# One-core post-norm layer: exponentials per head on ScalarE, residual on TensorE, a split tail group and more late buffers

## The chip, the cores and the metric

The kernel runs on one core of a Trainium2 chip. The core has five engines, each with its own in-order instruction stream: TensorE (PE, with its weight loads shown apart as PEld), VectorE (DVE), ScalarE (ACT), GpSimd (POOL) and SyncE (SP, used here only to start transfers). They wait for each other through semaphores that the kernel sets by hand. The metric is device time in microseconds; the profile adds the span of one profiled execution.

## The reference

The input x has 4096 tokens of 256 numbers. Two parts follow each other, each with a residual and a layer norm behind it.

```python
q = (x @ Wq + bq).reshape(B, T, 16, 16)
k, v = split((x @ Wdown + bdown) @ Wup + bup)           # 16 heads of 16
att = softmax(einsum('bthd,btgd->bthg', q, k) / 4)      # over the 16 heads g of the same token
x = layernorm(x + einsum('bthg,btgd->bthd', att, v).reshape(B, T, 256) @ Wout + bout)
topk_val, topk_idx = top_k(softmax(x @ Wg.T), 2)        # 8 experts, 2 per token, values normalised
out = sum over the 2 experts of  value * ((a * sigmoid(b)) @ Wo + bo),  a, b = split(x @ W1[e].T + b1[e])
x = layernorm(x + out)
```

Attention is between the 16 heads of one token, so tokens are independent until they are sorted by expert.

## The kernel before

Tokens lie on the 128 partitions, so there are 32 tiles of 128 tokens. Three stages run one after the other.

**First stage, slots.** `slots` unrolls 41 slots; slot s = 8m + j. In every slot each engine runs its own function `slot`, and `tile_of(m, j, lag, ...)` says which tile it serves: tile s - lag - 2. So one slot holds work for tiles of different age. In slot s the engines do the following, in this order.

- PE: the scores of tile s-3 (16 accumulating matmuls `ps_s <- sprod, eye`, line 474, which show as 32 instructions), the transposes of the attention output of tile s-5 (`ps_t <- onorm`, line 484), the latent of tile s, q and kv of tile s-1, then `ps_y` for tile s-5 (lines 519 and 520).
- ACT: layer-norm sums of tile s-6 (lines 626 to 634), in every fourth slot the exponentials of the gate (`gexp`, line 639), copies of `ot`, `lat`, then the attention exponentials of tile s-3 (line 661, one instruction of 256 columns), then the copies of q and kv of tile s-1, then `x1` of tile s-6 (line 688), and in every fourth slot a cast of an expert's weights (line 694).
- POOL: the products `sprod` of tile s-2 (line 806), `rstd` of tile s-6 (line 816), the low halves of the expert weights (line 820), and then the indirect DMAs that send a tile's rows to their expert's place in `routed_x`: `send_first` and `send_second` (line 772). In the slots up to the 39th, slot s sends tile s-11 first and tile s-12 second; the last four tiles are all sent in slot 39.
- DVE: the residual `res` of tile s-6 (line 931), `lraw` (line 935), in every fourth slot (s mod 4 = 2) the routing of a group of four tiles, whose last tile is s-7 (lines 940 to 1048, interleaved with the rest), `zsum` and `vprod` of tile s-4 (lines 966, 974), `smax` and `sdiff` of tile s-3 (lines 997, 1007), `osum` (line 1029) and `onorm` (line 1054) of tile s-4.

The routing of a group has two waits for other engines in it: `gz` needs `gexp` from ACT and stands ahead of `zsum` and `vprod` on DVE; `pos8` needs counts from PE. Its last step writes `posi`, the row numbers that the sends use. `slots` ends with slot 40; routing of the last group (tiles 28 to 31) falls into slot 38.

**Second stage, blocks.** After the last group DVE works out a table of 71 blocks of 128 rows, each of one expert. SP loads a block's rows (`xrow`), ACT and POOL split them into two bf16 parts (`x_hi`, line 716; `x_lo`, line 849), PE transposes them (line 555), ACT copies the result (line 710), and PE runs two halves of six matmuls (line 569) with weights whose expert number PE loads into a register with `value_load` (line 560). DVE adds biases (1107, 1109) and multiplies (1114); POOL sends the rows to `routed_g`. In PE's slot the transposes of block b+1 stand ahead of both halves of block b.

**Third stage, late tiles.** For each tile SP gathers two rows per token (`yg`), POOL adds them (`mixed_g`, line 871), PE transposes the sum (line 584), ACT and DVE split it (`gt_hi` line 735, `gt_lo` line 1163), PE multiplies with Wo (line 596), DVE adds the residual (1133) and takes the statistics (1150, 1138); for each group of four, POOL takes `rstd3` (877), DVE `shift3` (1156), ACT the norm (742). `mixed_g`, `gt_hi`, `gt_lo`, `gt_bank` and `wo_bank` have two buffers each; `yg` has eight.

## Time and profile before

| | us |
|---|---|
| median of 3 runs | 759.22 (757.54 to 759.63) |
| profiled execution | 759.44 |
| its span | 757.6 |
| busy: PE, DVE, POOL, ACT | 632.5, 602.8, 537.5, 295.7 |

The span is what the trace covers, from its first to its last instruction; the profiled execution's own time is 1.84 us longer. A busy share over the whole span mixes the three stages, which have different limits, so the stages are read apart.

### The profile page before, as it was taken

The page shows a single profiled execution, that of the slowest core. Times are in us where ns is not written, and L with a number is a line of the kernel's source. Part 1 is how long each engine was busy: PE and PEld are TensorE (multiplying, and loading weights), DVE is VectorE, ACT ScalarE, POOL GpSimd, SP SyncE. Part 2 cuts the span into 40 slices and gives each one's busy share as a digit, 9 for nine tenths or more (in the row PEclk, how much of TensorE's full clock was granted, in tenths as well). Part 3 has the DMA queues.
Part 4 walks back from the last instruction along what each step waited for, and adds up shares of the span by engine and source line. Part 5 has one row for each costly group of instructions (what it writes and reads, how often), then busy time and mean ns, then how long its engine had stood idle before and what let it go on. Part 6 is the DMA issues. An engine that isn't in the chain of part 4 may idle for free.

```text
span 757.6 us, 12457 instructions
## 1 busy us (share of the span) xinstructions
PE 632.5 (83%) x3357; PEld 448.6 (59%) x3380; DVE 602.8 (80%) x1002; ACT 295.7 (39%) x746; POOL 537.5 (71%) x461
## 2 busy tenths in 40 slices
PE   5899979989799897999972209999999999948884
PEld 3688868868677686878751104444444444427773
DVE  1299999999999999999999406787778787736884
ACT  3015343434344343434322314544454454413544
POOL 3887959899898988989861635566566666637772
PEclk9899989999999999999995559999999999978998
DMA  7210201302213112121013532434434434349952
GB/s 216 63 55 29 69 29 35 113 28 72 83 43 98 42 49 98 50 91 43 28 43 148 217 102 77 140 123 129 133 127 141 133 127 145 121 182 388 320 195 84
DMA packets 48306, 83.57 MB, mean 110 GB/s; under 512 B 6606, under 2 KB 30926, under 8 KB 47215
## 3 DMA queue, kind: packets, MB, share of 16 engines
q1 hardware_dynamic: 33038, 45.71, 19.2%
q0 software_dynamic: 8816, 27.21, 10.2%
q10 hardware_dynamic: 6384, 9.84, 3.7%
q8 instruction: 31, 0.51, 0.3%
q14 instruction: 37, 0.30, 0.1%
HBM read 49.50 MB, written 33.24 MB: 109 GB/s over the span
## 4 chain that ended last, share of the span: by engine, by line
PE 53%; POOL 18%; issue 17%; DVE 7%; DMA 2%; ACT 2%; POOLq 0%; SPq 0%; DVEq 0%; ACTq 0%
PE ps_s L474 14%; POOL sprod L806 10%; POOL routed_x L772 5%; PE ps_kv L569 4%; PE ps_t L569 4%; PE ps_q L569 4%; PE ps_p L569 4%; PE ps_s L569 4%; PE ps_y L569 4%; PE ps_s L596 3%; PE ps_o L555 2%; POOL w_lo L820 2%; DVE ps_o L1029 2%; PE ps_q L502 1%; PE ps_t L596 1%
## 5 line engine op out<-in xcount | busy, mean ns | idle before, releaser
L474 PE MATMUL ps_s<-sprod,eye 128*128 128x256 f32 x1024 | 239.7, 394 | 16.3 <-POOL sprod L806 12.6
L806 POOL TENSOR_TENSOR sprod<-qt,kv 128x4096 f32<-128x4096 f32 x32 | 229.4, 7171 | 26.0 <-ACT qt L668 14.2
L474 PEld LDWEIGHTS ps_s<-sprod,eye 128*128 128x128 f32 x1024 | 200.5, 198 | 51.5 <-POOL sprod L806 15.6
L974 DVE TENSOR_TENSOR vprod<-ps_p,kv 128x4096 f32<-128x4096 f32 x32 | 141.3, 4416 | 0.0
L1029 DVE TENSOR_REDUCE ps_o<-vprod 128x256 f32<-128x4096 f32 x32 | 141.3, 4417 | 0.0
L849 POOL TENSOR_TENSOR w_raw<-kv,w_raw 128x256 bf16<-128x256 f32 x71 | 47.1, 663 | 68.4 <-ACT w_raw L716 68.4
L859 POOL DMA_INDIRECT routed_g<-vprod,row_id x71 | 71.3, 1005 | 26.3 <-issue 19.4
L772 POOL DMA_INDIRECT routed_x<-x,posi x64 | 64.3, 1005 | 33.6 <-POOL x L784 20.2
L871 POOL TENSOR_TENSOR w_raw<-sprod 128x512 f32<-128x512 f32 x32 | 40.7, 1272 | 22.4 <-PE ps_q L584 8.9
L626 ACT ACTIVATE junk<-res 128x256 f32<-128x256 f32 x32 | 13.3, 417 | 96.9 <-DVE res L931 96.9
L555 PE MATMUL ps_o<-eye_b,w_raw 128*128 128x128 bf16 x284 | 27.8, 221 | 19.3 <-POOL w_raw L849 18.0
L710 ACT COPY xtok<-ps_o 128x512 bf16<-128x512 bf16 x71 | 41.4, 583 | 6.1 <-PE ps_o L555 4.5
L555 PEld LDWEIGHTS ps_o<-eye_b,w_raw 128*128 128x128 bf16 x284 | 21.4, 99 | 37.2 <-issue 18.9
L661 ACT ACTIVATE ps_p<-sdiff 128x256 f32<-128x256 f32 x32 | 12.4, 388 | 70.6 <-DVE sdiff L1007 70.3
L519 PE MATMUL ps_y<-wout,ot 128*128 128x264 f32 x128 | 36.1, 405 | 4.2 <-ACT ot L647 4.2
L1107 DVE TENSOR_TENSOR ps_kv<-ps_kv,sprod 128x512 f32<-128x512 f32 x24 | 16.7, 695 | 27.0 <-PE ps_kv L569 25.7
L519 PEld LDWEIGHTS ps_y<-wout,ot 128*128 128x128 f32 x128 | 24.8, 197 | 21.4 <-issue 13.5
L716 ACT CAST w_raw<-kv 128x256 bf16<-128x256 f32 x71 | 29.2, 411 | 18.7 <-DMA kv<-routed_x 18.5
L820 POOL TENSOR_TENSOR w_lo<-w_raw,w_hi 128x512 bf16<-128x512 f32 x32 | 36.3, 1151 | 0.0
L502 PE MATMUL ps_q<-wq,xt 128*128 128x264 f32 x128 | 34.7, 395 | 0.0
L647 ACT COPY ot<-ps_t 128x256 f32<-128x256 f32 x32 | 11.9, 371 | 56.2 <-PE ps_t L493 36.8
L997 DVE TENSOR_REDUCE smax<-ps_s 128x16 f32<-128x256 f32 x32 | 12.0, 376 | 27.2 <-PE ps_s L474 27.2
(186 smaller groups left out, 1221.5 us busy)
## 6 DMA issues: line engine op xcount, KB each, us to landing
sprod<-routed_g SPq DMA_DIRECT2D x32, 512.0 KB, 6.3
kv<-routed_x SPq DMA_DIRECT2D x71, 129.0 KB, 2.2
w_raw<-in_w_dram SPq DMA_DIRECT2D x8, 1024.0 KB, 5.3
xtok<-in_x_dram SPq DMA_DIRECT2D x32, 128.0 KB, 2.1
sprod<-in_b_dram ACTq DMA_DIRECT2D x8, 512.0 KB, 7.5
out_dram<-vprod ACTq DMA_DIRECT2D x8, 512.0 KB, 3.6
xt<-in_xT_dram SPq DMA_DIRECT2D x31, 128.0 KB, 2.1
routed_x<-pad SPq DMA_DIRECT2D x11, 129.0 KB, 3.8
```

Source lines behind the costliest of these rows:

```text
L474: mm = pe.matmul(ps_s[:, 0:HG], eye[:], sprod[:, b, k], start=(k == 0), stop=(k == DH - 1))
L502: pe.matmul(ps_q[:, 0:D + E], xt[:, jt % GT, c], wq[:, c], start=(c == 0), stop=False)
L519: pe.matmul(ps_y[:, 0:D + E], ot[:, c], wout[:, c], start=(c == 0), stop=False)
L555: tr = pe.transpose(ps_xt[:, at:at + P], xsplit[:, jb, s, c * P:(c + 1) * P], eye_b[:])
L569: mm = pe.matmul(hidden_bank[jb][half][:], xts[:, jb, x, kc], w[:, bass.ds(e, 1), at:at + HID].rearrange("p o n -> p (o n)"), start=(n == ...
L772: pool.indirect_dma_start(routed_x, bass.IndirectOffsetOnAxis(ap=posi[:, q % 2, n, s:s + 1], axis=0), x1[:, t], None).then_inc(sent[s][n], 16)
L806: pool.tensor_tensor(sprod[:, b].rearrange("p d (h g) -> p d h g", h=H), qr, kr, ALU.mult).then_inc(sprod_ready, 1)
L820: pool.tensor_tensor(w1_lo[:, bass.ds(g, 1), c * 512:(c + 1) * 512].rearrange("p o n -> p (o n)"), w1_raw[:, c * 512:(c + 1) * 512], w1_hi ...
L849: pool.tensor_tensor(xsplit[:, jb, 1], xrow[:, b % 6, 0:D], xsplit[:, jb, 0], ALU.subtract).then_inc(x_lo_done, 1)
L859: pool.indirect_dma_start(routed_g, bass.IndirectOffsetOnAxis(ap=row_id[:, b % 6:b % 6 + 1], axis=0), grow[:, b % 4], None).then_inc(g_out ...
L974: dve.tensor_tensor(vprod[:].rearrange("p (h d) g -> p h d g", h=H), ps_p[:, 0:HG].rearrange("p (h o g) -> p h o g", h=H, o=1).broadcast_t ...
L1029: dve.tensor_reduce(osum, vprod[:], AX.X, ALU.add).then_inc(norm_step, 1)
```

## The change

- **Exponentials head by head.** ACT copies the scores out of PSUM with a factor of -1/4 into `nscore`. DVE takes one minimum per head over them (`smin`); `smax` and `sdiff` are gone. ACT then takes 16 exponentials of 16 columns, each with its head's `smin` as bias. The copy stands ahead of `gexp` in ACT's slot; the 16 exponentials stand behind the copies of q and kv, where the one exponential stood ahead of them.
- **Residual on PE.** PE adds the tile's x to `ps_y` with one more f32 matmul against the identity; ACT's first layer-norm instruction reads `ps_y` and writes `res`. DVE's `res` is gone; `lraw` now stands behind `zsum`.
- **Tail.** The last routed group is split: tiles 28 to 30 are routed in slot 37, tile 31 in slot 38. The sends of tiles 24 to 27 are all issued in slot 35, those of 28 to 31 in slot 38.
- **Blocks.** PE's transposes of block b+1 move between the two halves of block b.
- **Late buffers.** `mixed_g`, `gt_hi` and `gt_lo` get four buffers, `gt_bank` and `wo_bank` three.

```diff
-        NORM, LN, ROUTE = 4, 4, 31
+        NORM, LN = 4, 4
+        GROUPS = [(t, GT) for t in range(0, T - GT, GT)] + [(T - GT, GT - 1), (T - 1, 1)]
...
+        def group_with(t):
+
+            return max(q for q, (first, n) in enumerate(GROUPS) if first <= t)
...
         def group_of(m, j, steady):
+            last = m * U + j - 7
+            for q, (first, n) in enumerate(GROUPS):
+                if first + n - 1 == last:
+                    return q, first, n, True
+            return 0, 0, 0, False
...
                     if past(GT):
-                        sp.wait_ge(res_ready, t - GT + 1)
+                        sp.wait_ge(y_ready, t - GT + 1)
...
                     if past(1):
-                        pe.wait_ge(diff_ready, t)
+                        pe.wait_ge(score_copied, t)
...
                     if past(1):
                         pe.wait_ge(lraw_ready, t)
+                        pe.wait_ge(ln_step, LN * (t - 1) + 1)
                     for c in range(NC):
                         pe.matmul(ps_y[:, 0:D + E], ot[:, c], wout[:, c], start=(c == 0), stop=False)
+                    pe.wait_ge(x_in[jt % GT], 16 * rounds(m, j, 3))
+                    pe.matmul(ps_y[:, 0:D], eye[:], xtok[:, jt % GT], start=False, stop=False)
...
                     for half in (1, 0):
+                        if half == 0:
+                            transposes()
...
-                    if past(2):
-                        pe.wait_ge(gt_lo_done, t - 1)
+                    if past(3):
+                        pe.wait_ge(gt_lo_done, t - 2)
...
-                    act.wait_ge(res_ready, t + 1)
+                    act.wait_ge(y_ready, t + 1)
...
-                    act.activation(junk[:], res[:, b], ACT.Copy, accum_out=xsum[:]).then_inc(ln_step, 1)
+                    act.activation(res[:, b], ps_y[:, 0:D], ACT.Copy, accum_out=xsum[:]).then_inc(ln_step, 1)
...
+                t, jt, live, past = tile_of(m, j, 1, steady)
+                if live:
+                    act.wait_ge(scores_ready, t + 1)
+                    if past(2):
+                        act.wait_ge(exp_ready, t - 1)
+                    act.activation(nscore[:, jt % 2], ps_s[:, 0:HG], ACT.Copy, scale=-QUARTER).then_inc(score_copied, 1)
...
-                    act.activation(ps_p[:, 0:HG], sdiff[:, jt % 2], ACT.Exp, scale=QUARTER).then_inc(exp_ready, 1)
...
+                    act.wait_ge(min_ready, t + 1)
+                    if past(1):
+                        act.wait_ge(norm_step, NORM * (t - 1) + 1)
+                        act.wait_ge(vprod_ready, t)
+                    for h in range(H):
+                        of_head = slice(h * H, (h + 1) * H)
+                        ins = act.activation(ps_p[:, of_head], nscore[:, jt % 2, of_head], ACT.Exp, bias=smin[:, h:h + 1], scale=-1.0)
+                    ins.then_inc(exp_ready, 1)
...
-                t = m * U + j - 11
-                if 0 <= t < T - GT:
-                    send_first(t)
-                if 0 <= t - 1 < T - GT:
-                    send_second(t - 1)
-                if t == T - GT:
+                at = m * U + j
+                if at - 11 in range(T - 2 * GT):
+                    send_first(at - 11)
+                if at - 12 in range(T - 2 * GT):
+                    send_second(at - 12)
+                if at == T + 3:
+                    for t in range(T - 2 * GT, T - GT):
+                        send_first(t)
+                    for t in range(T - 2 * GT, T - GT):
+                        send_second(t)
+                if at == T + 6:
                     for t in range(T - GT, T):
                         send_first(t)
                     for t in range(T - GT, T):
...
-                    if past(2):
-                        pool.wait_ge(gt_ready, t - 1)
-                    pool.tensor_tensor(mixed_g[:, jt % 2], yg[:, jt, 0], yg[:, jt, 1], ALU.add).then_inc(mixed, 1)
+                    if past(4):
+                        pool.wait_ge(gt_ready, t - 3)
+                    pool.tensor_tensor(mixed_g[:, t % 4], yg[:, jt, 0], yg[:, jt, 1], ALU.add).then_inc(mixed, 1)
...
-                    dve.tensor_reduce(smax[:], ps_s[:, 0:HG].rearrange("p (h g) -> p h g", h=H), AX.X,
-                                      ALU.max).then_inc(max_ready, 1)
+                    dve.tensor_reduce(smin[:], nscore[:, b1].rearrange("p (h g) -> p h g", h=H), AX.X,
+                                      ALU.min).then_inc(min_ready, 1)
```

## Rows read from the trace of the kernel before

**Rows 1.** Busy time per stage (window, length, engines, PE clock, DMA share, GB/s).
```profile
core 0: us, PE busy (x) PEld busy (x) DVE busy (x) ACT busy (x) POOL busy (x), PEclk, DMA share, GB/s
137.00:379.00 242.00, 221.49 (x1079) 179.65 (x1078) 233.78 (x365) 95.45 (x290) 220.89 (x121) 0.98 0.20 65
456.00:668.00 212.00, 203.22 (x1101) 101.42 (x1122) 165.63 (x244) 100.92 (x208) 128.49 (x205) 1.00 0.40 127
684.00:740.00 56.00, 51.16 (x439) 43.88 (x438) 44.58 (x118) 25.69 (x47) 40.73 (x35) 0.98 0.84 290
```
**Rows 2.** Timeline, POOL (start, length, what): `sprod` of tiles 27 and 31.
```profile
330.64 7.18 POOL L806 TENSOR_TENSOR sprod<-qt,kv 128x4096 f32<-128x4096 f32 x1
...
379.02 7.17 POOL L806 TENSOR_TENSOR sprod<-qt,kv 128x4096 f32<-128x4096 f32 x1
```
**Rows 3.** Timeline, DVE in a slot without routing.
```profile
372.83 0.36 DVE L997 TENSOR_REDUCE smax<-ps_s 128x16 f32<-128x256 f32 x1
...
373.23 0.42 DVE L1007 TENSOR_TENSOR sdiff<-ps_s,smax 128x256 f32<-128x256 f32 x1
...
373.57 4.42 DVE L1029 TENSOR_REDUCE ps_o<-vprod 128x256 f32<-128x4096 f32 x1
```
**Rows 4.** Timeline, PE: scores of two early tiles.
```profile
74.64 7.07 PE L474 MATMUL ps_s<-sprod,eye 128*128 128x256 f32 x32
...
85.08 7.12 PE L474 MATMUL ps_s<-sprod,eye 128*128 128x256 f32 x32
```
**Rows 5.** Groups of ACT (60 to 380 us) with a bias operand; then four in a row, timeline.
```profile
L634 ACT ACTIVATE veps<-sqsum,eps 128x1 f32<-128x1 f32 x26 | 7.7, 295 | 0.8
...
699.72 2.08 ACT L742 ACTIVATE vprod<-vprod,shift,rstd 128x256 f32<-128x256 f32 x4
```
**Rows 6.** Timeline, end of the first stage.
```profile
386.24 8.63 PE L474 MATMUL ps_s<-sprod,eye 128*128 128x256 f32 x32 [3.35 <-POOL sprod L806]
...
391.17 0.21 ACT L639 ACTIVATE gexp<-gdiff 128x32 f32<-128x32 f32 x1
...
407.23 0.57 POOL L816 TENSOR_TENSOR rstd<-veps,mhalf 128x1 f32<-128x1 f32 x1 [11.98 <-ACT veps L634]
...
414.64 0.42 DVE L1054 TENSOR_TENSOR onorm<-ps_o,zinv 128x256 f32<-128x256 f32 x1
...
423.63 0.20 DVE L940 TENSOR_TENSOR ps_o<-ps_o,rstd 128x32 f32<-128x32 f32 x1 [3.30 <-ACT x L688]
...
429.85 0.17 DVE L1048 CAST posi<-ps_o 128x8 uint32<-128x8 f32 x1 [0.65 <-DVE ps_o L1041]
...
431.55 0.96 POOL L772 DMA_INDIRECT routed_x<-x,posi  x1 [0.31 <-issue]
...
435.39 0.96 POOL L772 DMA_INDIRECT routed_x<-x,posi  x1 [0.30 <-issue]
...
443.43 0.97 POOL L772 DMA_INDIRECT routed_x<-x,posi  x1 [0.84 <-POOL x L784]
```
**Rows 7.** Timeline, PE in the block stage: transposes (L555) and first matmuls (L569).
```profile
454.23 1.49 PE L569 MATMUL ps_kv<-w_hi,xtok 128*128 x3 [0.81 <-ACT xtok L710]
...
463.85 0.39 PE L555 MATMUL ps_o<-eye_b,w_raw 128*128 128x128 bf16 x4
...
466.69 0.39 PE L555 MATMUL ps_o<-eye_b,w_raw 128*128 128x128 bf16 x4
...
488.48 1.03 PE L569 MATMUL ps_p<-w_hi,xtok 128*128 x4 [0.54 <-issue]
```
**Rows 8.** Timeline of the late stage: transposes (L584) and `shift3` (L1156).
```profile
688.10 0.63 PE L584 MATMUL ps_q<-eye,w_raw 128*128 128x128 f32 x4
...
691.70 0.63 PE L584 MATMUL ps_q<-eye,w_raw 128*128 128x128 f32 x4
...
698.24 1.03 DVE L1156 SCALAR_TENSOR_TENSOR shift<-mv,rstd 128x4 f32<-128x4 f32 x1
...
700.01 0.63 PE L584 MATMUL ps_q<-eye,w_raw 128*128 128x128 f32 x4 [0.87 <-DVE w_raw L1163]
...
747.66 0.14 DVE L1156 SCALAR_TENSOR_TENSOR shift<-mv,rstd 128x4 f32<-128x4 f32 x1
```

More of the change, by code:

```diff
@@ L125, in postln_kernel @@
         sprod = sb1("sprod", [P, 2, DH, HG])
-        smax = sb1("smax", [P, H])
-        sdiff = sb1("sdiff", [P, 2, HG])
+        smin = sb1("smin", [P, H])
+        nscore = sb1("nscore", [P, 2, HG])
         zsum = sb1("zsum", [P, H])
@@ L288, in postln_kernel @@
         veps3_ready, rstd3_ready, out_ready = sem("veps3_ready"), sem("rstd3_ready"), sem("out_ready")
-        NORM, LN, ROUTE = 4, 4, 31
+        NORM, LN = 4, 4
+        GROUPS = [(t, GT) for t in range(0, T - GT, GT)] + [(T - GT, GT - 1), (T - 1, 1)]
+        ROUTED = [0]
+        for _, size in GROUPS:
+            ROUTED.append(ROUTED[-1] + 23 + 2 * size)
         SPLIT = 7
@@ L517, in slot @@
                         pe.wait_ge(lraw_ready, t)
+                        pe.wait_ge(ln_step, LN * (t - 1) + 1)
                     for c in range(NC):
                         pe.matmul(ps_y[:, 0:D + E], ot[:, c], wout[:, c], start=(c == 0), stop=False)
+                    pe.wait_ge(x_in[jt % GT], 16 * rounds(m, j, 3))
+                    pe.matmul(ps_y[:, 0:D], eye[:], xtok[:, jt % GT], start=False, stop=False)
                     mm = pe.matmul(ps_y[:, 0:D + E], ones_b[:], by_split[:], start=False, stop=True)
                     mm.then_inc(y_ready, 1)
-                q, k, live, past = group_of(m, j, steady)
+                q, first, size, live = group_of(m, j, steady)
                 if live:
-                    pe.wait_ge(route_step, ROUTE * q + 23)
-                    for k in range(GT):
+                    pe.wait_ge(route_step, ROUTED[q] + 15 + 2 * size)
+                    for k in range(size):
                         for kk in range(k):
@@ L529, in slot @@
                         pe.matmul(ps_pos[:, k], before_b[:], member[:, k], start=(k == 0), stop=True)
-                    for k in range(GT):
-                        mm = pe.matmul(ps_tot, ones_b[:], member[:, k], start=(k == 0), stop=(k == GT - 1))
+                    for k in range(size):
+                        mm = pe.matmul(ps_tot, ones_b[:], member[:, k], start=(k == 0), stop=(k == size - 1))
                     mm.then_inc(count_ready, 1)
@@ L573, in block_slot @@
                         mm.then_inc(hidden_ready, 1)
+                else:
+                    transposes()
             block_slots(pe, block_slot)
@@ L634, in slot @@
                     act.activation(veps[:, b:b + 1], sqsum[:], ACT.Identity, bias=eps[:], scale=1.0 / D).then_inc(ln_step, 1)
-                q, k, live, past = group_of(m, j, steady)
+                t, jt, live, past = tile_of(m, j, 1, steady)
                 if live:
-                    act.wait_ge(route_step, ROUTE * q + 5)
-                    act.activation(gexp[:], gdiff[:], ACT.Exp).then_inc(gexp_ready, 1)
+                    act.wait_ge(scores_ready, t + 1)
+                    if past(2):
+                        act.wait_ge(exp_ready, t - 1)
+                    act.activation(nscore[:, jt % 2], ps_s[:, 0:HG], ACT.Copy, scale=-QUARTER).then_inc(score_copied, 1)
+                q, first, size, live = group_of(m, j, steady)
+                if live:
+                    act.wait_ge(route_step, ROUTED[q] + 5)
+                    act.activation(gexp[:, 0:size], gdiff[:, 0:size], ACT.Exp).then_inc(gexp_ready, 1)
                 t, jt, live, past = tile_of(m, j, 3, steady)
@@ L981, in slot @@
                     after_waits(dve)
-                    for n in range(GT):
-                        dve.max(top[:, n], score[:, n]).then_inc(route_step, 1)
+                    for i in range(n):
+                        dve.max(top[:, i], score[:, i]).then_inc(route_step, 1)
                 if live2:
@@ L987, in slot @@
                 if routed:
-                    dve.wait_ge(route_step, at + 12)
+                    dve.wait_ge(route_step, at + 8 + n)
                     after_waits(dve)
-                    for n in range(GT):
-                        dve.max_index(topi[:, n], top[:, n], score[:, n]).then_inc(route_step, 1)
+                    for i in range(n):
+                        dve.max_index(topi[:, i], top[:, i], score[:, i]).then_inc(route_step, 1)
                 if live1:
-                    dve.wait_ge(scores_ready, t1 + 1)
+                    dve.wait_ge(score_copied, t1 + 1)
@@ L1001, in slot @@
[L1001 to L1010 removed]
+                    dve.wait_ge(route_step, at + 8 + 2 * n)
@@ L1027, in slot @@
+                    dve.tensor_tensor(second[:, of, 1], top[:, 0:n, 1], vinv[:, 0:n], ALU.mult).then_inc(route_step, 1)
+                    dve.tensor_tensor(csum[:, of], vsum[:, 0:n], vinv[:, 0:n], ALU.mult).then_inc(route_step, 1)
                 if live2:
```

184 lines of the change are left out of this document (83 added, 101 removed).

## The prediction

> **What bounds the kernel now.** I read the windows by stage first, because a busy share over the span mixes three stages. Between 137 and 379 us DVE is busy 234 of 242 us and PE and POOL 221 each [rows 1]: three engines are nearly full and DVE looks like the bound. The timeline of POOL corrects that. `sprod` of tiles 27 and 31 start 48.38 us apart [rows 2], four slots, and POOL has no idle time ahead of any `sprod` between them; its short gaps lie inside the sends. So POOL sets the pace, 12.1 us a slot, and DVE keeps up with it by little. Before tile 9 there are no sends; there PE starts scores 10.44 us apart [rows 4], and PE and DVE share the bound. In the block stage PE is busy 203 of 212 us [rows 1]. In the late stage PE leads too, but DMA has a share of 0.84 and DVE and POOL are not far off [rows 1]. At the end of the first stage nobody is full: POOL waits 12 us for one `rstd` [rows 6], then works through its sends without a rest until 444.4.
>
> **First stage, per tile.** DVE loses two operations. `smax` to `sdiff` to `osum` start 0.40 and 0.34 us apart [rows 3], so `sdiff` with its wait is worth 0.40; `res` has the same size in and out, so again some 0.34. DVE gets 0.7 us per slot back, 24 us over 32 tiles. I count none of it in the steady part, since POOL's list there is the same as before: four `sprod`, eight sends, four `rstd`, four weight parts, 48.4 us.
>
> What has to be shown is that nothing new gets ahead of POOL. PE gains one f32 matmul of 256 columns, two instructions: 7.07/32 = 0.22 us each [rows 4], 0.44 in all. Its slot goes from 10.44 to 10.9 us, under POOL's 12.1. ACT gains a copy of 256 columns (0.4 us) and 16 exponentials of 16 columns for one of 256. The nearest row is an instruction with a bias operand on one column, 295 ns; four in a row take 2.08 us with 0.59 for one alone, so neighbours overlap by 0.1 [rows 5]. That is 16 x 0.20 + 0.1 = 3.3 us; the bounds are 16 x 0.15 = 2.4 if they overlap better, and 16 x 0.30 = 4.8 if not at all. I take 3.3: the overlapping row is the nearer one. ACT, busy 95 of 242 us (4.8 per slot), gets to about 8 of 12.1.
>
> The Trainium skill (ScalarE: Activation LUTs, Rules for kernel authors) says to budget about 0.3 us for every ACTIVATE with a bias operand plus 0.83 ns per element, which speaks against cutting one exponential into sixteen. By it the sixteen would take 5.0 us; by what follows that still fits, so the sum would be the same.
>
> Latency is closer. `gexp` now stands behind the copy of the scores on ACT, so in a routed slot DVE's `gz`, `zsum` and `vprod` wait until the slot's scores are done: 7.1 + 0.4 + 0.2 us after PE started them. I followed one such slot with these durations. Let PE start its scores at 0. `vprod` starts at 8.6, `smin` at 14.4, `osum` at 15.7, `onorm` ends at 21.5. PE's transposes of the next slot wait for that, 3.4 us after its own scores end, and that slot's copy of kv comes at 25.2. POOL needs it for `sprod` at 28. So 2.7 us are left; sixteen exponentials at 4.8 would leave 1.5. DVE needs 48.4 - 3 us per four slots and idles the 3 at `gexp`. Steady part: 0.
>
> Start: PE's slots grow by 0.44, which makes the first tiles late by about 2 us; against that ACT now copies q and kv ahead of the exponentials, so that tile 9's `sprod` need no longer wait for DVE's scores work. I take 0, bounds -3 and +3.
>
> **The end of the first stage.** Here the new place of `gexp` costs. Scores of tile 31 end at 386.24 + 8.63 = 394.9; `gexp` of the group 24 to 27 came at 391.2 [rows 6] and now must follow the copy, 395.3. From 391.4 to the end of `onorm` of tile 31 (415.06) DVE worked without a rest, 23.7 us; less `sdiff` and `res` that is 23.0, so `onorm` ends near 418.5, 3.4 later. Meanwhile `rstd` of tile 29 comes at about 408 (407.2 before), and POOL then sends: the second of tile 23, four firsts at (435.39 - 431.55)/3 = 1.28 and four seconds at (443.43 - 435.39)/4 = 2.01 [rows 6], 15.1 us, until 423.8. Only then follows `rstd` of tile 30, which came at 417.2: `x1` of tile 30 is ready at 425.6. Routing a group of four took from 423.63 to 430.0, 6.4 us [rows 6]. The group of three starts at 425.6 and, with ACT's sums of tile 31 ahead of its `gexp`, ends at 432.5; the group of one takes 5.5 more, 438.0, because DVE does them one after the other. The first of tile 31 then goes out at 438.3 to 439.3, four seconds follow, 447.3, against 444.4. So the sends that were moved ahead fill POOL's 12 us, but they stand in front of `rstd`: +2.9. Bounds: -6.4 if they did not delay routing (POOL's own list from 408 is 30 us long), +6 if each of the two routings waits once more.
>
> **Blocks.** 71 blocks took from 454.23 to 668, 3.01 us each, while two neighbouring transposes lie only 2.84 apart where nothing waits [rows 7]. The difference, 12 us, sits mostly between the transposes and the first half: 0.54 us of PE idle at 488.48, with no releaser shown [rows 7]. What stands there is the load of the expert number. When the transposes had to wait, PE's sequencer reached that load late, with only 0.24 us of queued work to hide it. In the new order six matmuls (1.3 us) stand in front of the load. The copy that the first half needs then has 1.3 us instead of a whole block; it takes 0.6 and its waits 0.2. I take 3.01 down to 2.89, -8, and -1 because the first block's first half no longer stands behind the second block's transposes. Bounds: -12 (no gaps left) and +2 (the copy sometimes late).
>
> **Late stage.** Without a hitch two tiles take 691.70 - 688.10 = 3.60, but four take 700.01 - 691.70 = 8.31 [rows 8], 1.1 more per group. The hitch is `shift3`: four elements take 1.03 us while POOL adds `mixed_g`, and 0.14 when POOL is idle [rows 8]; `gt_lo` is late by that, and PE's transposes, with two banks, wait 0.87 for it. With three banks the transposes go ahead; PE still waits for `gt_lo` ahead of the Wo matmuls, whose reserve of 0.6 does not cover the 0.95, so 0.35 stay. Six such groups: 6 x (1.11 - 0.35) = -4.6. The transfers allow it: the last gather is issued long before its tile's turn. Bounds: 0 and -6.7.
>
> **Sum.** 757.6 + 0 + 2.9 - 9.0 - 4.6 = 746.9, plus the 1.84 around the span: 748.7. The profiled execution is 0.2 above the median, which is no matter here. A difference under 0.3%, 2.3 us, can't be told from none.
>
> **Rivals.** (A) As forecast, 748.7: 0.50. (B) The blocks gain nothing, because the load of the number costs the same wherever it stands: 748.7 + 9 = 757.7. For it: many blocks show no gap, so the gap depends on something else than order; against it: gaps come right behind late transposes. 0.15. (C) The sends fit better at the end, POOL's list alone decides, -6.4 instead of +2.9: 739.4. For it: 12 us of idle POOL; against it: `rstd` stands behind the sends in program order. 0.12. (D) The other side: in routed slots the reserve of 2.7 us is used up, and POOL waits for kv. It decides as soon as scores-copy, `gexp` and DVE together are over 2.7 us later than I worked out. If the slip is 2.5 us, it comes once per group, six groups, 15 us: 763.7. For it: ACT's list is in order and twice as long; against it: even 4.8 us of exponentials leave 1.5. 0.13. (E) With more buffers POOL is nearly always inside `mixed_g` when `shift3` comes, and the wait is a whole addition (1.27) instead of 0.9: 0.35 kept becomes 0.7, so the late stage gains 2.5 instead of 4.6: 750.8. 0.10. The Trainium skill (SBUF — State Buffer, Who interferes with whom) says that a DVE instruction with two SBUF inputs and a GpSimd one that reads SBUF exclude each other, the later one waiting for the other's whole instruction. The 1.03 against 0.14 agrees.
>
> **Range and chances.** A, B, C and E lie between 739.4 and 757.7; D is left out but for its edge. With the start's 3 us the range is 739 to 760. Faster: A, C, E and a third of B, 0.77; same: the rest of B, 0.10; slower: D, 0.13. For the likeliest case alone, 744 to 754.
>
> **What would show it.** Right: `sprod` of tiles 27 and 31 still 48.4 apart; sixteen exponentials in 3.3 us; a DVE idle stretch at `gz` in routed slots; `rstd` of tile 30 behind the sends, last send near 447; blocks 2.9 apart; late groups of four 7.5 apart. Wrong: POOL idle ahead of `sprod` behind q or kv; gaps ahead of the first halves as before; last send under 441.

## The result and the profile after

The change made the kernel slower: 784.71 us median (784.05 to 785.5) against 758.71, ratio 1.0344 with a 95% interval of 1.0325 to 1.0363. The forecast of 748.7 was 36 us too low, and its range of 739 to 760 missed.

Cut at five marks, the two profiled executions compare as follows (us; the third column is experiment E6 below).

| stretch | before | after | E6 |
|---|---|---|---|
| start to `sprod` of tile 31 | 379.0 | 421.8 | 376.1 |
| to the last send | 64.4 | 66.1 | 62.1 |
| to the first half of the first block | 10.8 | 8.8 | 8.7 |
| to the last half of the last block | 212.8 | 200.0 | 201.3 |
| to the end of the span | 90.6 | 86.9 | 86.1 |
| span | 757.6 | 783.7 | 734.4 |

Blocks and late stage gained, by 12.8 + 2.0 and 3.7. The loss lies in the first stage: 42.8 us up to `sprod` of tile 31, which was forecast at 0, and 1.7 more from there to the last send. The rows of the changed kernel that answer to [rows 1] (windows, with their columns), and to [rows 2] and [rows 5] (timeline of POOL and ACT):

```profile
142.11:421.83 279.72, 231.74 (x1110) 190.03 (x1109) 248.01 (x321) 159.39 (x613) 220.73 (x121) 0.90 0.18 56
499.00:697.00 198.00, 196.42 (x1101) 97.77 (x1122) 160.72 (x243) 104.37 (x210) 122.89 (x207) 1.00 0.43 135
```

```profile
366.22 7.17 POOL L837 TENSOR_TENSOR sprod<-qt,kv 128x4096 f32<-128x4096 f32 x1
...
408.62 7.16 POOL L837 TENSOR_TENSOR sprod<-qt,kv 128x4096 f32<-128x4096 f32 x1 [3.13 <-ACT kv L695]
...
421.83 7.18 POOL L837 TENSOR_TENSOR sprod<-qt,kv 128x4096 f32<-128x4096 f32 x1
...
296.18 3.25 ACT L705 ACTIVATE ps_p<-nscore,smin 128x16 f32<-128x16 f32 x16
```

`sprod` of tiles 27 and 31 are now 55.61 us apart and POOL waits for kv in each group. The first window, from `sprod` of tile 11 to that of tile 31, holds what took 242 us before, and PE and POOL are idle for more of it. DVE is still busy 248 of 280 us, with two operations a tile fewer on its list. That is the row to distrust. Two rows of the page, the chain and the groups:

```profile
PE ps_s L485 30%; PE ps_kv L586 4%; DVE vsum_eps L1040 4%; PE ps_s L586 4%; PE ps_t L586 4%; PE ps_q L586 4%; PE ps_y L586 4%; PE ps_p L586 4%; POOL w_raw L907 3%; PE ps_q L513 3%; PE ps_kv L519 3%; PE ps_y L531 3%; PE ps_o L570 2%; PE ps_t L504 2%; PE ps_y L533 1%
...
L543 PE MATMUL ps_r<-member,before_b 128*128 128x8 bf16 x32 | 3.5, 173 | 72.8 <-DVE member L1046 72.8
```

`vsum_eps` is an addition on four columns, nine times in the run, and it has 4% of the chain. PE stands 72.8 us ahead of the matmuls that count the group's tokens, waiting for `member`. DVE's groups by line (busy, mean ns, idle before), and the timelines of DVE, POOL and PE around one of them:

```profile
L1040 DVE TENSOR_SCALAR vsum_eps<-vsum 128x4 f32<-128x4 f32 x5 | 27.7, 5533 | 0.2
L984 DVE TENSOR_REDUCE gz<-gexp 128x4 f32<-128x32 f32 x5 | 0.9, 186 | 16.5 <-ACT gexp L667 16.5
```

```profile
277.95 5.67 DVE L1040 TENSOR_SCALAR vsum_eps<-vsum 128x4 f32<-128x4 f32 x1
...
283.94 0.17 DVE L1046 TENSOR_TENSOR member<-onehot 128x32 bf16<-128x32 f32 x1
...
276.44 7.15 POOL L837 TENSOR_TENSOR sprod<-qt,kv 128x4096 f32<-128x4096 f32 x1
...
284.17 0.19 PE L543 MATMUL ps_r<-member,before_b 128*128 128x8 bf16 x1 [9.60 <-DVE member L1046]
...
284.56 8.57 PE L485 MATMUL ps_s<-sprod,eye 128*128 128x256 f32 x32
```

`vsum_eps` starts 1.5 us into a `sprod` and ends at 283.62, `sprod` at 283.59. In the kernel before the same instruction takes 0.16 to 0.44 us (group of DVE, whole run):

```profile
L1014 DVE TENSOR_SCALAR vsum_eps<-vsum 128x4 f32<-128x4 f32 x8 | 1.7, 208 | 0.0
```

In the changed kernel PE, in order, stops 9.6 us behind it, and the scores then run 8.57 us instead of 7.07. That second cost is TensorE's clock: it falls to the lower of its two levels (0.50, 1.2 GHz) in the stop and is back at the upper one (1.00, 2.4 GHz) only in the course of the scores, so that their stretch has 0.81 (windows, with the columns of [rows 1]):

```profile
278.00:284.00 6.00, 0.00 (x0) 0.00 (x0) 5.96 (x5) 5.97 (x21) 5.58 (x1) 0.50 0.00 0
284.00:293.00 9.00, 8.83 (x47) 7.58 (x48) 8.57 (x16) 1.17 (x5) 4.27 (x6) 0.81 0.04 15
293.00:302.00 9.00, 9.00 (x45) 7.43 (x44) 8.86 (x8) 7.46 (x30) 6.32 (x2) 1.00 0.13 46
```

The scores behind the six stops of the first stage take 8.57 to 10.16 us, 13.3 more in all than six of 7.07; the six that follow the routing in the kernel before take 6.5 more. By an estimate from these durations at most some 7 of the 42.8 us are the lower clock, and come with the stops. So there are two suspects: `gexp`, behind the copy of the scores, makes DVE wait 3.3 us a group, and `vsum_eps` stands still beside `sprod`. The first experiments were made when only the first had been seen.

The rest of the answering rows, for [rows 6] to [rows 8], from the timelines:

```profile
449.19 0.57 POOL L847 TENSOR_TENSOR rstd<-veps,mhalf 128x1 f32<-128x1 f32 x1 [11.25 <-ACT veps L655]
...
466.98 0.57 POOL L847 TENSOR_TENSOR rstd<-veps,mhalf 128x1 f32<-128x1 f32 x1
...
487.95 0.96 POOL L803 DMA_INDIRECT routed_x<-x,posi  x1 [0.84 <-POOL x L815]
...
501.79 0.39 PE L570 MATMUL ps_o<-eye_b,w_raw 128*128 128x128 bf16 x4
...
504.60 0.39 PE L570 MATMUL ps_o<-eye_b,w_raw 128*128 128x128 bf16 x4
...
731.27 0.60 PE L603 MATMUL ps_o<-eye,w_raw 128*128 128x128 f32 x4
...
735.76 1.27 DVE L1182 SCALAR_TENSOR_TENSOR shift<-mv,rstd 128x4 f32<-128x4 f32 x1
...
739.04 0.60 PE L603 MATMUL ps_q<-eye,w_raw 128*128 128x128 f32 x4
```

Blocks follow each other at 2.81, late groups of four at 7.77 (8.31 before), `shift3` takes 1.27, as long as the addition of `mixed_g` beside it.

### The profile page after: what moved, and what is told of

It reads as the page before. It is cut to its first block, busy times and chain, and to the rows that moved or that the text cites. A ratio compares the mean times of both kernels' runs of the same rounds, so it can differ in the third digit from the quotient of the medians.

```text
span 783.7 us, 13049 instructions
## 1 busy us (share of the span) xinstructions
PE 641.4 (82%) x3418; PEld 462.2 (59%) x3441; DVE 611.9 (78%) x962; ACT 399.8 (51%) x1259; POOL 530.1 (68%) x461
## 4 chain that ended last, share of the span: by engine, by line
PE 71%; issue 11%; DVE 7%; POOL 6%; DMA 3%; ACT 1%; POOLq 0%; SPq 0%; DVEq 0%; ACTq 0%
PE ps_s L485 30%; PE ps_kv L586 4%; DVE vsum_eps L1040 4%; PE ps_s L586 4%; PE ps_t L586 4%; PE ps_q L586 4%; PE ps_y L586 4%; PE ps_p L586 4%; POOL w_raw L907 3%; PE ps_q L513 3%; PE ps_kv L519 3%; PE ps_y L531 3%; PE ps_o L570 2%; PE ps_t L504 2%; PE ps_y L533 1%
## 5 line engine op out<-in xcount | busy, mean ns | idle before, releaser
L837 POOL TENSOR_TENSOR sprod<-qt,kv 128x4096 f32<-128x4096 f32 x32 | 229.1, 7159 | 44.1 <-ACT kv L695 41.9
L485 PE MATMUL ps_s<-sprod,eye 128*128 128x256 f32 x1024 | 242.3, 398 | 4.0 <-POOL sprod L837 4.0
L485 PEld LDWEIGHTS ps_s<-sprod,eye 128*128 128x128 f32 x1024 | 203.2, 201 | 37.2 <-POOL sprod L837 4.5
L705 ACT ACTIVATE ps_p<-nscore,smin 128x16 f32<-128x16 f32 x512 | 103.9, 261 | 32.9 <-DVE smin L1031 32.8
L895 POOL DMA_INDIRECT routed_g<-vprod,row_id x71 | 71.2, 1003 | 16.4 <-issue 10.5
L662 ACT ACTIVATE nscore<-ps_s 128x256 f32<-128x256 f32 x32 | 12.3, 383 | 116.9 <-PE ps_s L485 116.9
L543 PE MATMUL ps_r<-member,before_b 128*128 128x8 bf16 x32 | 3.5, 173 | 72.8 <-DVE member L1046 72.8
L543 PEld LDWEIGHTS ps_r<-member,before_b 128*128 128x128 bf16 x32 | 2.7, 104 | 76.3 <-DVE member L1046 76.3
L570 PE MATMUL ps_o<-eye_b,w_raw 128*128 128x128 bf16 x284 | 27.7, 221 | 12.4 <-POOL w_raw L885 11.9
L847 POOL TENSOR_TENSOR rstd<-veps,mhalf 128x1 f32<-128x1 f32 x32 | 18.0, 563 | 29.1 <-ACT veps L655 28.9
```

The source lines that it names most:

```text
L485: mm = pe.matmul(ps_s[:, 0:HG], eye[:], sprod[:, b, k], start=(k == 0), stop=(k == DH - 1))
L570: tr = pe.transpose(ps_xt[:, at:at + P], xsplit[:, jb, s, c * P:(c + 1) * P], eye_b[:])
L705: ins = act.activation(ps_p[:, of_head], nscore[:, jt % 2, of_head], ACT.Exp, bias=smin[:, h:h + 1], scale=-1.0)
L837: pool.tensor_tensor(sprod[:, b].rearrange("p d (h g) -> p d h g", h=H), qr, kr, ALU.mult).then_inc(sprod_ready, 1)
L895: pool.indirect_dma_start(routed_g, bass.IndirectOffsetOnAxis(ap=row_id[:, b % 6:b % 6 + 1], axis=0), grow[:, b % 4], None).then_inc(g_out ...
```

## The experiments

### First theory: the place of the routing's exponential

I took the stop of PE to come from `gexp` alone. E1 undoes its place, E2 takes PE's stop away, E3 puts the suspect into the kernel before, E4 takes ScalarE's load away.

**E1.** ScalarE's slot of the changed kernel, reordered:

```diff
+                    act.activation(gexp[:, 0:size], gdiff[:, 0:size], ACT.Exp).then_inc(gexp_ready, 1)
                     act.activation(nscore[:, jt % 2], ps_s[:, 0:HG], ACT.Copy, scale=-QUARTER).then_inc(score_copied, 1)
-                    act.activation(gexp[:, 0:size], gdiff[:, 0:size], ACT.Exp).then_inc(gexp_ready, 1)
```

> The changed kernel with the routing's exponential put back ahead of the copy of the scores in ScalarE's slot, nothing else. Theory (that exponential, behind the copy, makes VectorE's member late, and TensorE, in order, stops at the count matmuls some 10 us a group): the 42.8 us that the first stage lost come back nearly whole, 784.7 - 42.8 = 742, between 738 and 748, and TensorE's wait for member falls from 9.6 us a group to under 4.5. Rival 1 (sixteen short exponentials a tile fill ScalarE's slot): stays at 775 to 785. Rival 2 (the residual on TensorE delays y and the layer norm): stays at 775 to 785.

784.0 us, no change: outside the theory's range and inside that of both rivals, which E4, E6 and E9 speak against. DVE's wait at `gz` fell from 3.3 to 0.7 us, as it should, and PE still stops 9.1 to 11.9. The timelines of DVE and POOL in this kernel:

```profile
275.42 0.17 DVE L1040 TENSOR_SCALAR vsum_eps<-vsum 128x4 f32<-128x4 f32 x1
...
275.90 10.54 DVE L1046 TENSOR_TENSOR member<-onehot 128x32 bf16<-128x32 f32 x1
...
275.50 0.97 POOL L803 DMA_INDIRECT routed_x<-x,posi  x1 [0.84 <-DVE vsum L1036]
276.49 7.15 POOL L837 TENSOR_TENSOR sprod<-qt,kv 128x4096 f32<-128x4096 f32 x1
283.60 0.57 POOL L847 TENSOR_TENSOR rstd<-veps,mhalf 128x1 f32<-128x1 f32 x1
284.14 2.25 POOL L851 TENSOR_TENSOR w_lo<-w_raw,w_hi 128x512 bf16<-128x512 f32 x2
```

Against `sprod` DVE arrives 2.6 us earlier, `vsum_eps` slips through (in all groups but the first), and `member`, which adds two tiles of SBUF, stands 10.54 us, until POOL has finished `sprod`, `rstd` and both parts of `w_lo`. One wait took the other's place.

**E2.** The count matmuls of TensorE move from the end of their slot to behind the scores of the next slot:

```diff
                     mm.then_inc(scores_ready, 1)
+                q, first, size, live = group_of(m, j - 1, steady)
+                if live:
+                    pe.wait_ge(route_step, ROUTED[q] + 15 + 2 * size)
...
-                q, first, size, live = group_of(m, j, steady)
```

> The changed kernel with the count matmuls of the routing issued one slot later, behind that slot's scores; the routing's exponential stays behind the copy. Theory: TensorE no longer stops for member, and the scores run while VectorE works the routing out; in exchange VectorE waits for the counts until the scores (7.2 us) are through, so a part comes back: 745 to 770. Rival (VectorE's own wait of 3.3 us for the exponential, and what stands behind it on VectorE, is the loss, not TensorE's stop): 778 to 795.

775.3 us, between the theory's 770 and the rival's 778: PE's stop is worth some 9 us, most of the loss is elsewhere. `vsum_eps` takes 5.5 us in it.

**E3.** One wait in the kernel before, ahead of `gexp`:

```diff
+                    act.wait_ge(scores_ready, min(ts + 1, T))
                     act.wait_ge(route_step, ROUTE * q + 5)
```

> The kernel before with one wait more: in the routed slots ScalarE waits for that slot's scores ahead of the routing's exponential. Theory: this alone brings the loss of the first stage, 758.7 + 35 to 45 = 794 to 804. Rival (the place of the exponential hurts only together with the sixteen exponentials or the residual on TensorE): 757 to 766.

768.5 us: 2.5 over the rival's range, 26 under the theory's. PE's wait for `member` rises from 0.7 to 3.8 us a group to 4.4 to 4.7, `vsum_eps` stays at 0.16 to 0.26. So the late exponential by itself is worth 11 us here (1.0146, 1.0115 to 1.0177), a quarter of the loss.

**E4.** One exponential for sixteen, in the changed kernel:

```diff
-                    for h in range(H):
-                        ...
-                        ins = act.activation(ps_p[:, of_head], nscore[:, jt % 2, of_head], ACT.Exp, bias=smin[:, h:h + 1], scale=-1.0)
+                    act.activation(ps_p[:, 0:HG], nscore[:, jt % 2], ACT.Exp, scale=-1.0).then_inc(exp_ready, 1)
```

> The changed kernel with one exponential of 256 columns a tile in place of sixteen of 16, without the head's maximum as bias (its wait for the minimum stays). Theory: ScalarE loses about 3 us of work a tile, but the group's pace is set by the chain through member and the counts, so 778 to 786. Rival 1 of the first experiment (the sixteen exponentials set the pace): 740 to 752.

793.8 us, outside both: slower, with ScalarE's load cut. DVE's group of `vsum_eps` in this kernel:

```profile
L1037 DVE TENSOR_SCALAR vsum_eps<-vsum 128x4 f32<-128x4 f32 x4 | 32.9, 8232 | 0.1
```

The same instruction again, now 8.2 us: in one group it ends at 232.61, and the second part of `w_lo`, which follows `sprod` and `rstd` on POOL without a gap, at 232.58. Work that is gone elsewhere makes it longer; that fits an exclusion in time, not a load.

### Second theory: two small instructions shut out by `sprod`

The Trainium skill (SBUF — State Buffer, Who interferes with whom) says that DVE and POOL share one pair of SBUF ports under an exclusive lock, and its section SBUF: two separate sides names the DVE instructions that take it: those in a two-port mode, and those with two SBUF inputs against a POOL instruction that reads SBUF. E5 to E8 below agree with the rule; whether `vsum_eps` was in a two-port mode no row shows. In the traces so far only `vsum_eps` (SBUF to SBUF) and `member` (two SBUF inputs) stretched. The routing's other additions and products beside a `sprod`, with an operand in PSUM, did not, and neither did its reductions and maxima, from SBUF to SBUF too.

**E5.** In the changed kernel `vsum_eps` is put in PSUM, and `member` adds a PSUM copy of the second one-hot:

```diff
-        vsum_eps = sb1("vsum_eps", [P, GT])
+        second_hot = ps_o[:, 420:452].rearrange("p (t e) -> p t e", e=E)
+        vsum_eps = ps_o[:, 484:488]
...
+                    dve.tensor_tensor(second_hot[:, 0:n], iota8[:].rearrange("p (o e) -> p o e", o=1).broadcast_to([P, n, E]),
+                                      topf[:, 0:n, 1:2].broadcast_to([P, n, E]), ALU.is_equal)
...
-                    dve.tensor_tensor(member[:, 0:n], onehot[:, 0:n, 0], onehot[:, 0:n, 1], ALU.add).then_inc(route_step, 1)
+                    dve.tensor_tensor(member[:, 0:n], onehot[:, 0:n, 0], second_hot[:, 0:n], ALU.add).then_inc(route_step, 1)
```

> The changed kernel with two tiny results of the routing put in PSUM: vsum_eps, and a second copy of the one-hot of the second expert, which member adds (one more small addition a group). Nothing else moves. Theory now (VectorE's vsum_eps, 0.17 us when free, and member stand still for as long as GpSimd's sprod runs beside them; in the changed kernel they fall into it, 5.3 us a group): both fall to 0.2 us and most of the 42.8 us come back: 744 to 755, with the late routing exponential still costing what it cost the kernel before (11 us). Rival (the stretched instruction is only the place where VectorE waits for something else, such as its own late start): another instruction stretches, 778 to 788.

755.6 us, -29.1 against the changed kernel: 0.6 over the theory's range, 22 under the rival's. DVE and POOL in the timeline:

```profile
262.63 0.17 DVE L1041 TENSOR_SCALAR ps_o<-vsum 128x4 f32<-128x4 f32 x1
...
263.21 0.17 DVE L1049 TENSOR_TENSOR member<-onehot,ps_o 128x32 bf16<-128x32 f32 x1
...
261.11 7.15 POOL L838 TENSOR_TENSOR sprod<-qt,kv 128x4096 f32<-128x4096 f32 x1
```

Both run inside a `sprod`, each in 0.17 us.

**E6.** E5 and E1 together.

> The same two results in PSUM, and the routing's exponential back ahead of the copy of the scores. Theory: neither stretch nor late exponential is left, so the first stage is as long as before and blocks and late stage keep their gains: 738 to 746. Rival (sixteen exponentials or the residual on TensorE cost the first stage something by themselves): 750 to 765.

734.7 us, 3 under the theory's range, ratio to the kernel before 0.9674 (0.9646 to 0.9701). With the stretch gone, the place of `gexp` is worth 20.9 us, which E1 had hidden. `sprod` of tiles 27 and 31 are 48.34 us apart.

**E7.** The same two operands in PSUM in the kernel before.

> The kernel before with the same two results in PSUM. Theory: there vsum_eps and member already run in 0.17 us, beside GpSimd's sends and not beside sprod, so nothing is to be had: 756 to 761. Rival (PSUM itself makes the routing faster, whatever GpSimd does): 745 to 753.

760.0 us, 1.002 (1.0005 to 1.0034): no gain. PSUM is no faster by itself.

**E8.** The suspected cost alone, in the kernel before, behind `score` of the group:

```diff
+                    dve.tensor_scalar(spare[:], gz[:], GATE_EPS, None, ALU.add)
```

> The kernel before with one more small instruction on VectorE in each routed slot: a tensor_scalar like vsum_eps, 128x4 from SBUF to SBUF, into a tile that nobody reads, behind the score of the group, some 2.4 us into a sprod of 7.2 us on GpSimd. Theory: it stands still until that sprod ends, 4.5 us each, and eight of them on a VectorE that is 97% busy make 758 + 25 to 38 = 783 to 796. Rival (no stretch of a small instruction beside sprod): 0.2 us each, 757 to 761.

779.9 us, 1.029 (1.0258 to 1.0322), 3 us under the theory's range, 19 us over the rival's. The timelines of DVE and POOL:

```profile
255.56 4.39 DVE L973 TENSOR_SCALAR spare<-gz 128x4 f32<-128x4 f32 x1
...
252.75 7.16 POOL L807 TENSOR_TENSOR sprod<-qt,kv 128x4096 f32<-128x4096 f32 x1
```

The added instruction ends when `sprod` does (259.95 and 259.91). Of the eight, whose result nobody reads, five stand still for 3.5 to 4.4 us each, and the run is 21 us longer.

### The sizes of the other parts

E9 to E12 and E18 undo one part each in E6.

**E9.** E4's edit in E6.

> The kernel with two results in PSUM and the early routing exponential (734.7 us), and in it one exponential of 256 columns a tile in place of sixteen of 16 (without the head's maximum as bias). It prices the sixteen where nothing else is in their way. Theory (they lie beside GpSimd's sprod, which paces the first stage with 48.36 us for four tiles and no gap): 734.7 within 3. Rival (the sixteen lengthen the chain into VectorE and the end of the first stage): 722 to 730.

730.3 us, -4.4: outside the theory's range and 0.3 over the rival's, whose sign it has. In the trace the last `sprod` starts 2.4 us earlier and the stretch to the last send is 2.5 shorter; the steady pace is the same.

**E10.** The order of a block's transposes:

```diff
+                transposes()
                 b, jb, live, past = block_of(m, j, 3, steady)
...
-                        if half == 0:
-                            transposes()
```

> The same kernel of 734.7 us with the transposes of a block back ahead of the expert's number and both halves, as in the kernel before. The order of the blocks alone: by the change's own traces (3.01 us a block before, 2.84 after, 71 of them) 734.7 + 12 to 15 = 746 to 750. By the prediction's term of 9: 742 to 745. Rival (the blocks got shorter because of what is ahead of them): 733 to 737.

749.5 us, +14.8: by the traces' own count, and not by the prediction's 9.

**E11.** The late buffers back to two:

```diff
-                    if past(4):
-                        pool.wait_ge(gt_ready, t - 3)
-                    pool.tensor_tensor(mixed_g[:, t % 4], yg[:, jt, 0], yg[:, jt, 1], ALU.add).then_inc(mixed, 1)
+                    if past(2):
+                        pool.wait_ge(gt_ready, t - 1)
+                    pool.tensor_tensor(mixed_g[:, jt % 2], yg[:, jt, 0], yg[:, jt, 1], ALU.add).then_inc(mixed, 1)
...
```

> The same kernel of 734.7 us with the late stage's buffers back to two each (mixed_g, gt_hi, gt_lo, and the banks of both). Theory (the late stage gained 3.6 us by them, of the 4.6 predicted): 737.5 to 740. Rival (the gain comes from elsewhere, such as the place of the buffers): 734 to 736.

740.2 us, +5.5, 0.2 over the theory's range. The profiled spans are 2.5 apart, the late stages in them 4.0 (90.1 against 86.1): the sign is the theory's, the size lies around the forecast 4.6.

**E12.** The tail in one group of four, its sends in one go:

```diff
-        GROUPS = [(t, GT) for t in range(0, T - GT, GT)] + [(T - GT, GT - 1), (T - 1, 1)]
+        GROUPS = [(t, GT) for t in range(0, T, GT)]
...
-                if at == T + 3:
...
+                if at == T + 7:
```

> The same kernel of 734.7 us with the last four tiles routed in one group and sent in one go, as in the kernel before. In this kernel the stretch from the last sprod's start to the last send takes 62.2 us against 64.4 before, so by the trace the tail as three and one is worth 2.2 us and this run gives 736 to 738. By the prediction's term (the sends of tiles 24 to 27, held back, cost 2.9): 731 to 733.

736.5 us, +1.8. A difference of 0.25% can't be told from none (E6's own runs lie between 731.8 and 736.2), so that the tail as three and one helps is not shown; that it costs the prediction's 2.9 in this kernel, which would have given 731 to 733, is not borne out.

### Which edit brought the routing beside `sprod`

On the first group's slot, ScalarE in the kernel before and in E1, and POOL in both (timelines):

```profile
109.73 0.39 ACT L661 ACTIVATE ps_p<-sdiff 128x256 f32<-128x256 f32 x1 [5.39 <-DVE sdiff L1007]
...
110.37 0.60 ACT L675 COPY kv<-ps_kv 128x512 f32<-128x512 f32 x1
...
111.10 7.16 POOL L806 TENSOR_TENSOR sprod<-qt,kv 128x4096 f32<-128x4096 f32 x1 [6.36 <-ACT qt L668]
```

```profile
107.68 0.59 ACT L695 COPY kv<-ps_kv 128x512 f32<-128x512 f32 x1 [0.42 <-PE ps_kv L519]
...
109.74 2.46 ACT L705 ACTIVATE ps_p<-nscore,smin 128x16 f32<-128x16 f32 x12 [1.48 <-DVE smin L1031]
...
108.39 7.14 POOL L837 TENSOR_TENSOR sprod<-qt,kv 128x4096 f32<-128x4096 f32 x1 [3.22 <-ACT kv L695]
```

Before, the exponential waits for `sdiff`, which DVE writes just ahead of `vsum_eps`, and the copy of kv stands behind it; so `sprod` starts only when `member` is done (110.08). The change puts the copies first. In E1 `sprod` starts 2.7 us earlier, and `vsum_eps` comes at 109.88, 1.5 us into it.

**E16.** That edit alone, in the kernel before:

```diff
-                    act.activation(ps_p[:, 0:HG], sdiff[:, jt % 2], ACT.Exp, scale=QUARTER).then_inc(exp_ready, 1)
...
                     act.copy(kv[:, jt % GT], ps_kv[:]).then_inc(kv_copied, 1)
+                    act.activation(ps_p[:, 0:HG], sdiff[:, jt % 2], ACT.Exp, scale=QUARTER).then_inc(exp_ready, 1)
```

> The kernel before with one edit of the change alone: ScalarE's copies of the queries and of the keys and values ahead of the exponential of the scores (still one, behind sdiff). Theory: the sprod of a routed slot no longer waits until VectorE has written the routing's sdiff, starts some 2.7 us earlier, and vsum_eps or member stand still beside it, 4 to 8 us a group: 775 to 792. Rival (VectorE's new order, not the copies, brings the two together): 752 to 761.

765.8 us (761.6 to 770.2), 1.0109 (1.0071 to 1.0148): short of the theory, 5 over the rival. The eight executions fall into two lots, four from 761.6 to 763.5 and four from 768.1 to 770.2. The profiled one, 762.0, is of the first lot; what makes the second 7 us longer, such as a second hit, no trace shows. In the profiled one DVE's timeline has the first group hit, and the next one not:

```profile
109.43 3.80 DVE L1014 TENSOR_SCALAR vsum_eps<-vsum 128x4 f32<-128x4 f32 x1
...
161.41 0.18 DVE L1020 TENSOR_TENSOR member<-onehot 128x32 bf16<-128x32 f32 x1
```

Here `member` is 0.83 us ahead of the next `sprod` (162.24), and free, as in all later groups of this execution. The edit alone is not enough for the loss.

**E14** and **E13.** E1 with the exponentials back ahead of the copies, one of 256 columns (E14) and all sixteen (E13):

```diff
+                    act.wait_ge(min_ready, t + 1)
...
                     act.copy(qt[:, jt % 2], ps_q[:, 0:D]).then_inc(q_copied, 1)
...
-                    act.wait_ge(min_ready, t + 1)
```

> The changed kernel with the routing's exponential first, one exponential of 256 columns a tile (without the head's maximum as bias), and that exponential back ahead of the copies of the queries and of the keys and values; vsum_eps and member stay in SBUF. Theory (the place of the copies released sprod into the routing): vsum_eps and member back at 0.2 us, 732 to 744. Rival (VectorE's new order did it): 770 to 785, as with the routing exponential alone.

> The same with all sixteen exponentials ahead of the copies. Theory: no stretch either, but the keys' and values' copy is 2.9 us later than with one exponential, and GpSimd waits for it where it had less to spare: 738 to 760, between the run with one exponential and 20 us above it. Rival (VectorE's new order did it): 770 to 790.

733.0 and 741.3 us, with `member` at 0.18 us in every group and `vsum_eps` at 1.05 at most, both tiles still in SBUF. DVE's groups in E13, whole run:

```profile
L1040 DVE TENSOR_SCALAR vsum_eps<-vsum 128x4 f32<-128x4 f32 x7 | 4.9, 694 | 0.2
L1046 DVE TENSOR_TENSOR member<-onehot 128x32 bf16<-128x32 f32 x7 | 1.2, 175 | 0.0
```

Undoing that one place gives back 42.7 of E1's 784.0. With both tiles in SBUF it is necessary for the loss; by E16 it isn't sufficient.

**E15** and **E17.** E1 with PSUM operands for the first group only (E15), and for the first three (E17, with `q < 3` for `q == 0`):

```diff
+                    denom = vsum_eps0 if q == 0 else vsum_eps
...
+                    dve.tensor_tensor(member[:, 0:n], onehot[:, 0:n, 0], second_hot[:, 0:n] if q == 0 else onehot[:, 0:n, 1], ALU.add).then_inc(route_step, 1)
```

> The changed kernel with the routing's exponential first, and vsum_eps and member's second one-hot in PSUM in the first group of tiles only; the other eight groups keep them in SBUF. Theory A (each stall holds up TensorE's scores and the next copies, GpSimd runs dry and the next routing meets the next sprod, so that the loss renews itself): one freed group is enough, 734 to 745. Theory B (each group's own order brings vsum_eps or member beside sprod): 775 to 784.

> The changed kernel with the routing's exponential first, and vsum_eps and member's second one-hot in PSUM in the first three groups of tiles; the later groups keep them in SBUF. Theory (VectorE gains 0.95 us a group on GpSimd as long as nothing stands still, so from the fourth group on member is through 2 us before the next sprod; one hit sets VectorE back and the next group is hit again): no stretch in any group, 733 to 741, although five groups are as in the kernel of 784. Rival (each group's own order brings the hit): four or five groups stretch, 755 to 772.

783.2 and 736.6 us. How far `member` starts ahead of the next `sprod`, and what it took (us, from the timelines of DVE and POOL; E6 and the first groups named are in PSUM):

```
group             second       third        fourth        fifth
before           1.04  0.17   1.26  0.18   1.55  0.18    1.82  0.17
E6 (all PSUM)    0.11  0.17   1.03  0.17   1.98  0.17    2.95  0.17
E15              0.23  7.44   0.58 10.53   0.61 10.56    0.61 10.56
E1               0.22  7.44   0.59 10.54   0.59 10.54    0.21  7.42
E17 (three)      0.13  0.17   1.07  0.17   2.15  0.18    3.47  0.18
```

Left alone, DVE gains nearly 1 us a group on POOL (its group takes 47.4 us in E6, POOL's 48.4), so the margin grows and groups four to nine need no help. A hit sets DVE back by 7 to 10 us and POOL runs dry behind it; the next routing meets the next `sprod` again. Three groups freed are enough and one is not, because in the second group the margin is only 0.1 to 0.2 even where nothing stood still ahead of it (E6, E15). So E15 lies in theory B's range, while the renewal of theory A shows only with E17. By the table two freed groups would be enough; that was not run. `vsum_eps`, in SBUF again, takes 1.04 us in E17's groups five and six, the end of a `sprod`, so "no stretch in any group" holds for `member` alone.

**E18.** E6 with the residual back on DVE at the head of its slot:

```diff
-                    pe.matmul(ps_y[:, 0:D], eye[:], xtok[:, jt % GT], start=False, stop=False)
...
+                    dve.tensor_tensor(res[:, b4], ps_y[:, 0:D], xtok[:, jt4 % GT], ALU.add).then_inc(res_ready, 1)
```

> The kernel of 734.7 us with the residual back on VectorE at the head of its slot (0.41 us a tile), and off TensorE. Theory: VectorE's four tiles take 47.4 us in that kernel and GpSimd's 48.36; with 1.65 more VectorE paces with 49.0, 0.7 us a group: 737 to 742. Rival (the addition hides, as the prediction's term of 0 for the steady first stage has it): 732 to 736.

740.4 us, +5.7, in the theory's range for another reason: four tiles still take 48.35 us. The last `sprod` is 0.8 us later, and the stretch to the last send takes 66.0 instead of 62.1. In it `rstd` of tile 29 comes 3.1 us later behind that `sprod` (27.1 against 24.0), at the end of a stretch in which DVE has little rest: 1.3 us between 387.6 and 412.

## Why the prediction was wrong, step by step

- **"Steady part: 0"**, at the end of the paragraph that begins "Latency is closer", is the step that failed: +42.8. The slot that it followed has `vprod`, `smin`, `osum` and `onorm` in it and none of the routing's small instructions, as if they cost nothing wherever they fall. Two of them, `vsum_eps` and `member`, take 0.17 us only while POOL is not in `sprod`. In the changed kernel `vsum_eps` falls into it and takes 3.1 to 5.7 us in each of six groups; in E1 it is mostly `member`, with 7.4 to 10.5. E5 gives 29.1 us back by two operands, E8 makes the cost anew in the kernel before.
- **"Start: ... tile 9's `sprod` need no longer wait for DVE's scores work"** saw the releasing edit and booked it as a gain. What then lies beside that `sprod` on DVE was not asked. E13 and E14 show that the edit is needed for the loss. Why the second group's margin is 0.1 to 0.2 us in E1 and E6 and 0.83 in E16 has no run of its own.
- **Rival E** had the same exclusion, for `shift3` only. There the wait came true: 1.27 us, a whole addition. Its price did not: the late stage gained 3.7, where E had 2.5.
- **The followed slot** had `gexp` late by 3 us, rightly, but left out the count matmuls, which stop PE until `member`; moving them gives 9.4 back (E2). The late `gexp` as a whole is worth 11 us in E3, 20.9 with the stretch gone (E5 to E6), and 0.7 with it (E1). Nor did it count the lower clock behind each stop, at most some 7 us by the estimate above. **Rival D** named the sign, POOL waiting for kv (41.9 us in the run; 22.4 of them in the six waits from tile 10 on, the rest at the start, where E6 waits too), by another way than its reserve of 2.7; 763.7 was too little.
- **Sixteen exponentials, 3.3 us**: 3.25. They hide in the steady part as claimed, which is 48.40 us for four tiles without them (E9); at the start and the end together they cost 4.4.
- **Residual**: "none of it in the steady part" holds (E18); of the 5.7 us that it is worth at the two ends, the sum had only its part of the 0.7 for `sdiff` and `res` at the end.
- **End of the first stage, +2.9**: +1.7 in the changed kernel, with `rstd` of tile 30 behind the sends as worked out. With `gexp` first the stretch is 2.3 shorter than before (E6), so much of the cost was `gexp`'s; the split itself is worth 1.8 in E12, which is within the noise.
- **Blocks, -9**: the order was the cause (E10), the size too small; that the load of the expert number is what the new order hides has no run of its own. -14.8 in the traces and in E10. The gaps went altogether (2.81 a block), which had been the bound of -12; the start of the stage gave 2.0 for 1.
- **Late stage, -4.6**: -3.7 in the changed kernel, -4.5 in E6; the buffers are its cause (E11).

With what the traces measured the sum is 757.6 + 42.8 + 1.7 - 2.0 - 12.8 - 3.7 = 783.6, the span but for rounding. It closes by construction, since the terms are differences between the stretches of the two spans; the causes rest on the experiments.

E6, E9 to E14, E17 and E18 beat both kernels by over 1%. The fastest is E6 (734.7) with all of the change kept, and E9 (730.3) if the head's maximum is given up.

## What to carry to other kernels

When an edit lets GpSimd start earlier, list what VectorE runs at that time and look for small additions and products that work from SBUF alone; here one operand in PSUM took them out of the way. An engine's busy share hides such a wait, since the instruction counts as busy: compare the mean ns of each group with the same group elsewhere. Two waits on one chain mask each other, so undo suspects in pairs before a suspect is cleared: E1 alone showed 0.7 us, behind E5 20.9.

## What the hardware showed unasked

- `member` was shut out when it started 0.21 to 0.61 us ahead of the recorded start of `sprod`, and free at 0.74 (E14) and 0.83 (E16). So by the records it is shut out somewhat before the recorded start of `sprod`; whether POOL takes hold that early or `member` reaches its data that late, they don't tell.
- An indirect send on POOL need not shut it out: E16's `member` ran in 0.18 us at 161.41, inside a send from 161.24 to 162.21. E1's at 275.90 started inside a send too, later in it, and was shut out, so the end of a send is not cleared. `vsum_eps` took 0.44 us at 350.06 in the kernel before, inside a send from 349.48 to 350.54, against 0.16 to 0.18 in six of the other seven groups.
- Where `member` started 0.21 to 0.23 us ahead of `sprod` it got its turn at that `sprod`'s end (7.4 us); where it started 0.57 to 0.61 ahead, only behind the `rstd` and `w_lo` that followed without a gap (10.5). What decides that stays open.
